# Masks before variances, statistics spread between rows, selection on logits, a shorter routing and an earlier first product in a fused embedding, S4 and expert kernel

## The edit

On GpSimd the masks of a triple come ahead of the inverse deviation. In the second norm 12 tiles of statistics come before the rows, and then five tiles after each triple of rows. The two best experts are selected on the logits in PSUM, without the exponential. The prefix sums over the tiles become one scan over 456 columns in expert-major order, which a `keep` vector of ones and zeros restarts at each expert; the matrix of the ranks has 1 subtracted, so that no count is subtracted later. Both positions of a token are computed in one pass. The ranks of the slot tiles have a semaphore of their own, the low parts of the first two weight pieces come before the expert table, and the first product waits for these two pieces alone. TensorE's loops over slot tiles take four tiles a pass instead of two.

```diff
         g_log, g_ex, sel1, sel2 = [A[:, XT + GE * n:XT + GE * (n + 1)] for n in range(4)]
         selS, g_t, posf = [A[:, 7 * WEXP + GE * n:7 * WEXP + GE * (n + 1)] for n in range(3)]
+        sel12 = A[:, XT + 2 * GE:XT + 4 * GE]
+        keep = A[:, 6 * 2048:6 * 2048 + GE]
+        posw = A[:, 6 * 2048 + GE:6 * 2048 + 3 * GE]
...
-        zero57, mx, sm, pfa, pfb = [gs(TILES) for _ in range(5)]
+        mx, sm = [gs(TILES) for _ in range(2)]
+        pf = gs(2 * TILES).rearrange("p (j w) -> p j w", w=2)
         lo2, hi2, id2 = [gs(TILES).bitcast(F16).rearrange("p (j w) -> p j w", w=2) for _ in range(3)]
-        tot, pd, off = [gs(E) for _ in range(3)]
+        pd, off = [gs(E) for _ in range(2)]
+        tot = g_log.rearrange("p (e j) -> p e j", e=E)[:, :, TILES - 1]
         pdi, pdj = [gs(E).bitcast(I32) for _ in range(2)]
-        pint, lint = [gs(TILES).bitcast(I32) for _ in range(2)]
+        pint, lint = [gs(2 * TILES).bitcast(I32) for _ in range(2)]
...
+        AHEAD, PER = 12, 5
...
             for q in range(PT // 3):
                 inv_std(q)
             for k in range(TRIPLES):
-                inv_std(PT // 3 + k)
                 if k + 4 < TRIPLES:
                     masked(k + 4)
+                inv_std(PT // 3 + k)
             def gather(k):
...
             rows3 = rows[0:TOKENS, 0:D].rearrange("(j p) d -> p j d", p=P)
             std_group(0)
-            std_group(1)
             rows_high(0)
             rows_high(1)
             for k in range(TRIPLES2):
-                if k == 3:
-                    std_group(2)
+                for g in range(1, GROUPS):
+                    if 3 * (k + 2) == BOUNDS[g]:
+                        std_group(g)
                 if k + 2 < TRIPLES2:
                     rows_high(k + 2)
                 gate_copy(k)
...
             dve.wait_ge(S["h1_ready"], 32)
-            def group_stats(g):
-                for k in range(BOUNDS[g], BOUNDS[g + 1]):
-                    v.bn_stats(stats_all[:, 12 * k + 6:12 * k + 12], H3[:, k, EARLY:D]).then_inc(S["ln2_step"], 1)
-                    if k > BOUNDS[g]:
-                        group_aggr(k - 1)
-                group_aggr(BOUNDS[g + 1] - 1, True)
-            def group_aggr(k, last=False):
-                dve.wait_ge(S["ln2_step"], 2 * k + 1)
-                ins = v.bn_aggr(mv2[:, 2 * k:2 * k + 2], stats_all[:, 12 * k:12 * k + 12])
-                ins.then_inc(S["ln2_step"], 1)
-                if last:
-                    dve.wait_ge(S["ln2_step"], 2 * k + 2)
-                    dve.sem_inc(S["var2_ready"], 1)
+            def tile_stats(k):
+                v.bn_stats(stats_all[:, 12 * k + 6:12 * k + 12], H3[:, k, EARLY:D]).then_inc(S["ln2_step"], 1)
+            def tile_aggr(k):
+                dve.wait_ge(S["ln2_step"], k + 1)
+                v.bn_aggr(mv2[:, 2 * k:2 * k + 2], stats_all[:, 12 * k:12 * k + 12]).then_inc(S["aggr_step"], 1)
+            def some_stats(a, b):
+                for k in range(a, b):
+                    tile_stats(k)
+                    if k > a:
+                        tile_aggr(k - 1)
+                if b > a:
+                    tile_aggr(b - 1)
+                for g in range(GROUPS):
+                    if b > a and b == BOUNDS[g + 1]:
+                        dve.wait_ge(S["aggr_step"], b)
+                        dve.sem_inc(S["var2_ready"], 1)
             def group_rows(g):
                 dve.wait_ge(S["std2_ready"], g + 1)
...
                         last = v.tensor_scalar(x64[k % 3][:, D * s:D * (s + 1)], H3[:, j, :], mv2[:, 2 * j:2 * j + 1],
                                                std2[:, j:j + 1], ALU.subtract, ALU.mult)
                     last.then_inc(S["x64_ready"], 1)
+                    some_stats(min(AHEAD + PER * k, TILES), min(AHEAD + PER * (k + 1), TILES))
                     if k:
                         rows_low(k - 1)
...
                                 X16[:, 3 * k:3 * k + 3, 0, :], ALU.subtract).then_inc(S["row_ready"], 1)
             dve.wait_ge(S["early_stats"], TILES)
-            group_stats(0)
-            group_stats(1)
-            group_rows(0)
-            group_stats(2)
-            group_rows(1)
-            group_rows(2)
+            some_stats(0, BOUNDS[1])
+            some_stats(BOUNDS[1], AHEAD)
+            for g in range(GROUPS):
+                group_rows(g)
             rows_low(TRIPLES2 - 1)
...
             dve.wait_ge(S["row_ready"], TRIPLES2)
             dve.wait_ge(S["gate_done"], TILES // 3)
             logits = bank(7, GE)
-            g.add(v.memset(zero57, 0.0))
+            g.add(v.memset(keep, 1.0))
             g(v.tensor_reduce(mx, j3(logits), AX.X, ALU.max))
+            g.add(v.memset(keep.rearrange("p (e j) -> p e j", e=E)[:, :, 0], 0.0))
             v.tensor_tensor(j3(g_log), j3(logits), per_tile(mx), ALU.subtract).then_inc(S["exp_in"], 1)
-            dve.wait_ge(S["exp_out"], 1)
-            def first_max(scores, sel):
-                g(v.tensor_reduce(mx, j3(scores), AX.X, ALU.max))
+            def first_of(scores, sel):
                 g(v.tensor_tensor(j3(g_t), j3(scores), per_tile(mx), ALU.is_equal))
                 g(v.tensor_tensor(j3(g_t), j3(g_t), per_expert(rev_sb[:, :]), ALU.mult))
                 g(v.tensor_reduce(mx, j3(g_t), AX.X, ALU.max))
                 g(v.tensor_tensor(j3(sel), j3(g_t), per_tile(mx), ALU.is_equal))
-            first_max(g_ex, sel1)
-            g(v.scalar_tensor_tensor(out=g_log, in0=sel1, scalar=-2.0, in1=g_ex, op0=ALU.mult, op1=ALU.add))
-            first_max(g_log, sel2)
+            first_of(logits, sel1)
+            g(v.scalar_tensor_tensor(out=posf, in0=sel1, scalar=-1e30, in1=logits, op0=ALU.mult, op1=ALU.add))
+            g(v.tensor_reduce(mx, j3(posf), AX.X, ALU.max))
+            first_of(posf, sel2)
             g(v.tensor_tensor(selS, sel1, sel2, ALU.add))
             dve.sem_inc(S["sel_ready"], 1)
+            dve.wait_ge(S["exp_out"], 1)
             g(v.tensor_reduce(sm, j3(g_ex), AX.X, ALU.add))
             g(v.reciprocal(sm, sm))
             g(v.tensor_tensor(j3(g_ex), j3(g_ex), per_tile(sm), ALU.mult))
             g(v.tensor_tensor(posf, g_ex, selS, ALU.mult))
             dve.sem_inc(S["cw_ready"], 1)
             dve.wait_ge(S["ranks_done"], 1)
-            g(v.tensor_copy(cnt, bank(1, GE)))
-            for e in range(E):
-                g.add(v.tensor_tensor_scan(j3(incl)[:, :, e], j3(cnt)[:, :, e], zero57, 0.0, ALU.add, ALU.add))
-            g.sync()
-            g(v.tensor_copy(tot, j3(incl)[:, TILES - 1, :]))
-            g(v.tensor_tensor(incl, incl, cnt, ALU.subtract))
+            g(v.tensor_tensor_scan(incl, keep, bank(1, GE), 0.0, ALU.mult, ALU.add))
             g(v.tensor_scalar(pdi, tot, float(SUB * P - 1), None, ALU.add))
             g(v.tensor_scalar(pdj, pdi, 8, 8, ALU.arith_shift_right, ALU.logical_shift_left))
             g.add(v.tensor_copy(pd, pdj))
...
             g(v.tensor_copy(ord_i, ordf))
             dve.sem_inc(S["order_ready"], 1)
             dve.wait_ge(S["ranks_done"], 2)
-            g(v.tensor_tensor(cnt, bank(0, GE), incl, ALU.add))
+            g(v.tensor_tensor(j3(cnt), j3(bank(0, GE)), incl.rearrange("p (e j) -> p j e", e=E), ALU.add))
             g(v.tensor_tensor(j3(cnt), j3(cnt), per_expert(off), ALU.add))
-            g.add(v.tensor_tensor(g_t, cnt, sel1, ALU.mult))
-            g(v.tensor_tensor(g_log, cnt, sel2, ALU.mult))
-            g.add(v.tensor_reduce(pfa, j3(g_t), AX.X, ALU.add))
-            g(v.tensor_reduce(pfb, j3(g_log), AX.X, ALU.add))
-            for w, pf in enumerate((pfa, pfb)):
-                g(v.tensor_copy(pint, pf))
-                g.add(v.tensor_scalar(lint, pint, P - 1, None, ALU.bitwise_and))
-                g(v.tensor_scalar(pint, pint, 7, None, ALU.arith_shift_right))
-                g.add(v.tensor_copy(lo2[:, :, w], lint))
-                g(v.tensor_copy(hi2[:, :, w], pint))
+            g(v.tensor_tensor(posw.rearrange("p (w n) -> p w n", w=2), cnt.unsqueeze(1).broadcast_to((P, 2, GE)),
+                              sel12.rearrange("p (w n) -> p w n", w=2), ALU.mult))
+            g(v.tensor_reduce(pf, posw.rearrange("p (w j e) -> p j w e", w=2, e=E), AX.X, ALU.add))
+            g(v.tensor_copy(pint, pf.rearrange("p j w -> p (j w)")))
+            g.add(v.tensor_scalar(lint, pint, P - 1, None, ALU.bitwise_and))
+            g(v.tensor_scalar(pint, pint, 7, None, ALU.arith_shift_right))
+            g.add(v.tensor_copy(lo2.rearrange("p j w -> p (j w)"), lint))
+            g(v.tensor_copy(hi2.rearrange("p j w -> p (j w)"), pint))
             dve.sem_inc(S["lo_split"], 1)
...
             for r in range(1, E - 1):
                 g(v.scalar_tensor_tensor(out=t_rank, in0=kcol_sb[:, :], scalar=end[:, r:r + 1],
                                          in1=t_rank, op0=ALU.is_ge, op1=ALU.add))
-            g.add(v.tensor_copy(t_ranki, t_rank))
+            g(v.tensor_copy(t_ranki, t_rank))
```

(42 more changed lines are left out.)

## What the kernel has to compute

```python
# text embedding: three tables, by the range of the id
out = out + jnp.where(mask[..., None], e, 0.0)        # e = tab[local] @ proj.T
...
h = h + _L0_attn_ref(_layernorm(h, axis=-1), ...)     # S4 convolution, then silu
...
gate = jax.nn.softmax(flat_x @ w_gate.T, axis=-1)
topk_scores, topk_idx = jax.lax.top_k(gate, TOP_K)    # TOP_K = 2 of 8
cw = (jax.nn.one_hot(topk_idx, N_EXPERTS) * topk_scores[..., None]).sum(axis=1)
h = jax.nn.gelu(jnp.einsum('td,edh->teh', flat_x, W1) + b1, approximate=False)
y = jnp.einsum('teh,ehd->ted', h, W2) + b2
out = jnp.einsum('ted,te->td', y, cw)
```

## The kernel as it stood

| | before |
|---|---|
| median of 3 runs | 1029.29 us (1028.56 to 1029.63) |
| profiled execution | 1029.28 us, span 1027.5 us |
| TensorE busy | 903.7 us, 88% of the span |
| VectorE / GpSimd / ScalarE busy | 673.3 / 463.3 / 378.4 us |
| mean granted TensorE clock | 0.929 |
| share of the chain that ended last | TensorE 71%, VectorE 18%, GpSimd 4%, ScalarE 2% |
| the six lines of the expert products (L1254 to L1256, L1269 to L1271) | 11% of the chain each |

### Profiler output for the unedited kernel

How to read it: one execution, slowest core, us unless ns; L and a number is a source line. 1 busy time by engine, 2 the same in 40 slices (tenths; PEclk the granted TensorE clock), 3 DMA queues, 4 the chain that set the end, 5 groups by cost and what they waited for, 6 DMA issues and landing times.

```text
span 1027.5 us, 27459 instructions
## 1 busy us (share of the span) xinstructions
PE 903.7 (88%) x8485; PEld 779.5 (76%) x8486; DVE 673.3 (66%) x1720; ACT 378.4 (37%) x728; POOL 463.3 (45%) x404
## 2 busy tenths in 40 slices
PE   6996778936536799999999999999999999999994
PEld 4764448926423688888888888888888888888884
DVE  8996553699799666666757676555556464655552
ACT  1113566637710343443434343323333232323330
POOL 6765331000001156565655556554645555555543
PEclk9998998966655799999999999999999999999997
DMA  8960000065570546555555654444444444444432
GB/s 232 208 117 1 1 1 2 3 209 197 166 188 11 95 105 137 121 132 122 131 124 122 129 120 92 78 78 78 69 83 70 82 70 79 72 74 81 72 62 31
DMA packets 128338, 98.75 MB, mean 96 GB/s; under 512 B 84154, under 2 KB 116289, under 8 KB 128161
## 3 DMA queue, kind: packets, MB, share of 16 engines
q0 software_dynamic: 26448, 39.21, 22.9%
q1 hardware_dynamic: 78140, 43.30, 16.9%
q10 hardware_dynamic: 23704, 15.65, 5.3%
HBM read 48.86 MB, written 32.49 MB: 79 GB/s over the span
## 4 chain that ended last, share of the span: by engine, by line
PE 71%; DVE 18%; POOL 4%; issue 4%; ACT 2%; DMA 1%; DVEq 0%; POOLq 0%; SPq 0%; ACTq 0%
PE PS L1254 11%; PE PS L1255 11%; PE PS L1256 11%; PE PS L1271 11%; PE PS L1269 11%; PE PS L1270 11%; PE PS L1185 3%; POOL std_all L389 1%; PE PS L1131 1%; DVE stats_all L820 1%; ACT arena L553 1%; DVE arena L977 1%; DVE arena L791 1%; DVE arena L974 1%; POOL ring_arena L403 1%
## 5 line engine op out<-in xcount | busy, mean ns | idle before, releaser
L604 ACT ACTIVATE arena<-PS,b_sb 128x256 f32<-128x256 f32 x512 | 214.5, 470 | 418.0 <-PE PS L1256 409.9
L441 POOL DMA_INDIRECT out_rows<-arena,sid x128 | 239.6, 1872 | 270.6 <-DVE arena L1069 238.8
L1254 PE MATMUL PS<-arena 128*128 128x256 f16 x1024 | 279.9, 273 | 14.2 <-issue 14.2
L1255 PE MATMUL PS<-arena 128*128 128x256 f16 x1024 | 279.9, 273 | 0.0
L1256 PE MATMUL PS<-arena 128*128 128x256 f16 x1024 | 279.9, 273 | 0.0
L1269 PE MATMUL PS<-arena 128*128 x1024 | 279.1, 273 | 0.0
L1271 PE MATMUL PS<-arena 128*128 x1024 | 279.1, 273 | 0.0
L1270 PE MATMUL PS<-arena 128*128 x1024 | 279.1, 273 | 0.0
L427 POOL DMA_INDIRECT arena<-rows,sid x128 | 137.0, 1070 | 216.9 <-DVEq L1002 172.4
L1061 DVE SCALAR_TENSOR_TENSOR arena<-PS,arena 128x512 f32<-128x512 f32 x64 | 44.3, 692 | 228.2 <-issue 214.2
L1048 DVE TENSOR_TENSOR arena<-arena 128x512 f16<-128x512 f32 x256 | 177.3, 692 | 8.8
(11 more groups left out here) (221 smaller groups left out, 919.5 us busy)
## 6 DMA issues: line engine op xcount, KB each, us to landing
ring_arena<-in_wts SPq DMA_DIRECT2D x28, 512.0 KB, 3.7
out_rows<-arena ACTq DMA_DIRECT2D x1, 7296.0 KB, 23.3
arena<-in_xP SPq DMA_DIRECT2D x18, 384.0 KB, 10.0
rows<-arena ACTq DMA_DIRECT2D x1, 3840.0 KB, 13.3
rows<-arena ACTq DMA_DIRECT2D x1, 2304.0 KB, 8.7
arena<-in_wts SPq DMA_DIRECT2D x4, 512.0 KB, 5.6
arena<-rows,sid POOLq DMA_INDIRECT x128, 2.8
arena<-arena SPq DMA_TRANSPOSE x128
```

The costliest lines, as they stand in the source:

```text
L441: pool.indirect_dma_start(out, bass.IndirectOffsetOnAxis(ap=sid[:, c:c + 1], axis=0), ys[k % 2][:, D * u:D * (u + 1)], None, compute_op=AL ...
L604: nc.scalar.activation(hg[q][:, 256 * c:256 * (c + 1)], bank(2 + q, 256, 256 * c), ACT.Gelu, bias=b1_sb[:, bass.ds(e * FCH + (2 * q + c), 1)],
L1254: t.matmul(dst, hi, xhi[s][:, 256 * c:256 * (c + 1)], start=c == 0, stop=False)
L1255: t.matmul(dst, hi, xlo[s][:, 256 * c:256 * (c + 1)], start=False, stop=False)
```

## Forecast, written ahead of the run

TensorE was taken to bind the kernel without gaps from the span's 341st microsecond, so only an earlier first product gains; 14 + 2 + 3.4 + 3.5 = 23 us gave 1006.5 us, range 1000 to 1014.

## On the chip

Change in run time: -2.2%.

The changed kernel takes 1006.36 us (median of 4 runs, 1003.83 to 1008.0) against 1029.38 us before: ratio 0.9776, 95% interval 0.9754 to 0.9797. It is faster by 23.0 us.

What follows compares the result with a forecast made beforehand.

Steps and rivals of the forecast that it cites:

- Text stage: Ahead of the convolution: with the masks ahead, eight triples at 4.82 us instead of 6.35, and the late first, gain 14 us.
- The floor: In the text stage: the work TensorE (4.65 us) and ScalarE (4.82 us) have anyway per triple binds once the masks are ahead.
- The count: In the text stage: eight triples run at the new pace, 12.2 us go, and the first, late one gives some 2 more.
- Second norm: Statistics spread between rows: rows start about 4.5 us sooner, nine triples run at about 3.1 us instead of 2.07; net 2 us.
- ScalarE's standstill: In the second norm: ScalarE's standstill of 7.9 us goes when rows start after 12 tiles of statistics instead of 27.
- Routing: Expert selection and positions: one reduction and the exponential wait go, one scan replaces eight, the position split runs once; 3.4 us.
- First product: Start of the experts: two weight pieces right behind the ranks allow it 4.6 us sooner; transposed rows may hold it, so 3.5.
- The experts' part: From the span's 341st microsecond on: TensorE binds without gaps between products, so only starting the first product sooner gains.
- The strongest way to the other side: Loops of four expert tiles: TensorE's queue stalls at each of 14 passes, 25 us, to 1031 us; slower 0.03.

## Afterwards

### Why the prediction was right, and where a step of it was not

The forecast was 1006.5 us (1000 to 1014), with the text stage as the main term; measured were 1006.36 us. **The main cause is the order of two operations on GpSimd in the text stage:** with the masks ahead of the inverse deviation and nothing else changed, the kernel takes 1014.76 us instead of 1029.2, and with that order alone put back the changed kernel takes 1021.94 instead of 1006.36.

- *Text stage, forecast 14 us, measured 14.61.* Before, a triple took 6.35 us because masks stood in GpSimd's queue behind an inverse deviation whose statistics needed the projection before; TensorE stood idle for 1.70 us in each. That reading was right: with the two operations exchanged and nothing else changed, TensorE's waits for masks behind 90 us of the span fall from 19.3 us in nine to 5.4 us in one. The floor was named wrongly: it was put at 4.82 us of ScalarE's work, found by taking only its longest idle time off. ScalarE had three shorter waits for TensorE in each triple as well (0.47, 0.25 and 0.32 us) and was busy for 3.8 us; the triple now takes 4.58 us, all of it TensorE's own work. The count was off too: the forecast took 1.53 us off eight triples, 12.2 us, and 2 for the late first one. In the traces there are seven even intervals, three of 6.35 and four of 6.17 us; with the change they fell from 43.70 to 32.05 us, by 11.65, and the triples ahead of them gave 2.96. A floor that was too high and a count and period that were too large offset each other, so the nearly right size is in part luck.
- *Second norm, forecast 2 us, measured 1.05 and for another reason.* This step was wrong. It was argued that with statistics spread between the rows the rows start 4.5 us sooner, the standstill of ScalarE (7.9 us) goes, and nine triples take about 3.1 us instead of 2.07; these terms come to 3.1 us, and what makes 2 of them was not said. The rows did start 4.16 us sooner behind the convolution, but the stretch from there to the last low part grew by 3.11 us, so 1.05 us were left. With the statistics in groups again the last low part came 109.15 us after the convolution's start, with the spread 109.13: the spread is worth nothing. VectorE has the statistics and the rows to do, and where they are mixed it sets the pace, 3.06 us a triple. ScalarE's standstill did not go; it was cut into waits of 0.87 to 2.21 us for VectorE's rows, ahead of each triple from the second to the tenth. In both orders ScalarE begins the tenth triple at the same time, 89.60 us (groups) and 89.61 us (spread) after the convolution's start, and from there it sets 2.07 us a triple. The 1.05 us came almost all from a side effect that the forecast did not name: an aggregation no longer waits for the aggregation before it, and the 57 tiles take 14.30 us instead of 15.23. That is what differs in the code and in the rows; no run changes this semaphore alone.
- *Routing, forecast 3.4 us, measured 3.44.* From the first reduction on the logits to the sum of the scores it takes 8.58 us instead of 10.01, but the memset in front holds it for 0.36 us instead of 0.02; the prefix sums take 1.13 us instead of 3.01; the positions take 5.07 instead of 5.63. This is read from the two traces; no run puts these steps back alone.
- *First product, forecast 3.5 us, measured 3.22.* With four weight pieces and the table in front again the kernel takes 1010.35 us instead of 1006.36, and the product comes 3.45 us later behind the slot ids. The forecast said that the transposed rows might hold the product before the full 4.6 us are had; they do, by 1.3 us.
- *The experts' part, forecast unchanged.* It grew by 1.02 us in the profiled execution. TensorE's loops over four slot tiles a pass are not the reason: with two tiles a pass it takes 687.14 us, with four 687.27. It follows the time in which TensorE's granted clock stays at its lower level behind the first product: 3.4 us with 686.25 us in the kernel before, 5.7 us with 687.27 after, 2.9 us with 685.58 in the changed kernel with its statistics grouped again. A product takes 0.21 us at the lower level and 0.11 at the higher, so each microsecond there costs half of one; with half of that time taken off, the part takes 684.1 to 684.6 us in all seven kernels. This is a comparison of traces: no run sets the clock.
- *The strongest way to the other side*, stalls of TensorE's queue in loops of four tiles, did not happen: from 330 to 990 us of the span TensorE is busy for 660.00 of 660 us in either form. The Trainium skill, page "Advanced Engine Details and Errata", section "ISA Cache", gives TensorE 128 KB for instructions, and the page "TensorE: Matmul & The Clock Gate", section "Part 2: What happens when you issue a matmul", speaks of a 64-byte matmul instruction. By these a pass of four tiles, with 4 x 192 matmuls and weight loads, would be about 49 KB if a weight load is as large, an estimate. The measured equality of the two loops agrees with that; no run here has a loop near 128 KB.

The terms forecast come to 22.9 us, the medians differ by 23.0, the two profiled spans by 21.3: the profiled execution of the changed kernel, 1008.0 us, was the slowest of its four. The close hit of the total is thus partly luck: the norm's term was too large by 1 us, a loss of 1 us was not foreseen, the errors within the text stage offset each other, and the profiled execution alone would have shown 21.3 us.

### What to carry to other kernels

Where engines pass work round in a circle, look at what stands in a queue in front of the operation that the circle waits for. If it waits for something which that operation does not need, exchanging the two can give back the idle time of the engine that then binds, here 14.4 us for one line. Before spreading work to end another engine's standstill, ask whether the engine that does the work is itself busy all the time; if it is, the order may change nothing, as here (109.13 against 109.15 us). And when a floor is estimated by taking idle time off an engine's period, take off all its waits, not the longest one.

### What was not expected of the hardware

- The granted clock of TensorE rose between 2.9 and 5.9 us after the first product of the experts, over seven kernels with the same products there; it did not go by whether the product was held by a transfer (2.9, 5.7, 5.8 and 5.9 us) or not (3.4, 4.9 and 4.9 us). What sets it within a run stays open. At 0.21 against 0.11 us for a product, 3.0 us more of it would cost 1.5 us, an estimate; it may be part of the 4.2 us by which the four runs of the changed kernel differ, which no run separates.
- One scan of 456 columns took 1.10 us, where eight of 57 columns had taken 1.44: 2.4 ns a column, while a multiply or compare of 456 columns took 0.63 us. The sum of one PSUM and one SBUF operand that is read in expert-major order (L949) took 0.96 us, where in plain order (L943 before) it took 0.63.
- Waiting for the aggregation before it as well, and not for its own statistic alone, cost each of 57 aggregations on VectorE 0.016 us (15.23 against 14.30 us in all). The Trainium skill, page "VectorE: DVE Perf Modes", section "The DRAIN you can't avoid", measures that semaphores between copies on VectorE cost nothing extra; here both forms signal after every instruction, and what differs is which event is waited for.
